# One product of three pairs instead of one pair and then two, in the attention loop of an audio tower

## The chip, the cores and the metric

The kernel runs on one core of a Trainium2 chip. The metric is the device time of one execution in microseconds. Five engines work side by side: TensorE (PE, with its weight loads PEld), VectorE (DVE), ScalarE (ACT), GpSimd (POOL) and SyncE (SP), which issues transfers. They are ordered among each other by semaphores alone.

## The reference

The input x is 4 x 750 x 64 in float32. Three blocks follow each other:

- A local window of 9 rows: additive scores `tanh(q + k + b) . v` over the window, a softmax, a weighted sum. 742 rows are left.
- Attention over all 742 rows of a batch: layer norm, q, k and v, scores with a relative bias from a table, softmax, scale, product with v, projection, a second layer norm, a residual sum.
- A mixture of 8 experts with the two largest gates per row: layer norm, gate logits, softmax, top 2, then for each expert `gelu(x W1 + b1) W2 + b2`, weighted and summed, and a residual sum.

```
attn = softmax(einsum('bnc,bmc->bnm', q, k) + rel_bias) * scale
out  = layernorm(einsum('bnm,bmc->bnc', attn, v) @ proj_w + proj_b)
```

## The kernel before

The 742 rows of a batch are padded to 756 and cut into 6 tiles of 126 rows (NT = 6, P = 126). There are 4 batches (B), so the attention loop of every engine runs over n = 0 to 23, one tile of queries per step. All 8 PSUM banks have fixed users: banks 0 to 3 take the scores, 4 and 5 the transposed probabilities, 6 the value products and what is around them, 7 the half steps and the gate work.

One tile of queries goes through four engines. PE writes two score matmuls (scores, L1200 to L1214). DVE adds the bias and takes the row maximum (L669). ACT takes the exponential with the row sum (probs, L929). PE transposes the six chunks of keys (probs_up, L1216 to L1227), and ACT copies them out of PSUM into pT in two instructions (probs_out, L938). Three tiles of queries make a group g (GT = 3, eight groups). When a group's pT is complete, PE multiplies it with the values (values, L1229). The six key chunks are accumulated in bank 6, even chunks into partitions 0 to 63, odd ones into 64 to 127; chunks 2p and 2p+1 make a pair. ACT copies the sums out (sums_out, L947), PE transposes them (values_rows, L1244), and DVE adds the two halves (attention_out, L679).

PE's order is written out by hand in the loop at L1284. An iteration n issues probs_up(n), scores(n + 2), and then whatever is filed under n: a half step for the keys and queries of batches 2 and 3 (n = 4 to 15, L1158), value_rows for the values of the next batch (n = 4, 10, 13, L1140), and gate work of finished batches (post, L1254, filed in PE_POST at L221). The product of group g = n // 3 - 1 is issued in two parts: one pair at n % 3 == 1 and two at n % 3 == 2. The last group, 7, is issued whole behind the loop at L1333, followed by values_rows of group 6 and the feed-forward loop.

The waits that bear on this: values waits for pT (pT_ev), for bank 6 to be read (o_read) and, with the first pair alone, for v_ev, the count of value tiles that DVE has moved from bank 6 to vals (values_biased, L605). The semaphore pv_mm rises with the last matmul of a product and releases sums_out, and with at least g - 1 of it ACT may overwrite pT. post(b, 1) waits for ACT's copy nS of post(b, 0). post(b, 3) waits for cw_done, the end of DVE's top-2 softmax of the gates (DVE_POST at L225, L764). probs_up(n) waits for both copies of n - 1.

Of the kernel before, what the change touches and what calls it, by code (L numbers as in the profile page):

```python
# [15 lines left out]
NT = -(-NW // P)  # L16
# [20 lines left out]
GT = 3  # L37
NG = B * NT // GT
# [4 lines left out]
def at_least(eng, sem, value):  # L43

    if isinstance(value, int) and value <= 0:
        return
    eng.wait_ge(sem, value)
# [11 lines left out]
def audio_tower(nc, xrow, xcol, w_qry, w_key, tok_v, tok_b, ln1_g, ln1_b, qkv_w, qkv_b, rtable, scale,  # L59
# [5 lines left out]
    with ExitStack() as ctx:  # L65
# [3 lines left out]
        def sem(name):  # L69
            return ctx.enter_context(nc.semaphore(name))  # L70
# [5 lines left out]
        def f32(t):  # L76
# [110 lines left out]
        hT_mm, hF_ev, k_mm, k_out, v_mm, v_ev = (  # L187
            sem("hT_mm"), sem("hF_ev"), sem("k_mm"), sem("k_out"), sem("v_mm"),
            sem("v_ev"))
        q_mm, q_out, s_mm, s_max, p_done = (sem("q_mm"), sem("q_out"), sem("s_mm"),  # L190
                                               sem("s_max"), sem("p_done"))
        pT_mm, pT_ev, pv_mm, oT_ev, o_mm = sem("pT_mm"), sem("pT_ev"), sem("pv_mm"), sem("oT_ev"), sem("o_mm")
# [801 lines left out]
        def _(pe):  # L994
# [92 lines left out]
            def window_out(b):  # L1087
                j, hf = b // 2, b % 2
                pe.wait_ge(awT_ev, b + 1)
                if b == 0:  # L1090
                    pe.wait_ge(xrow_in, 2 * B * 16)
                if b == 3:
                    pe.wait_ge(h0_out, 3)
                for i in range(NT):
                    last = i == NT - 1
                    ins = mm(ps[0:P, OUT[b], C * i:C * i + C], awT[:, hf, i, :], xr[0:P, j, i, hf, :], start=True,  # L1096
                             stop=last)
                    if not last:
                        ins = mm(ps[0:P, OUT[b], C * i:C * i + C], awE[:, hf, i, :], xr[0:P, j, i + 1, hf, :],  # L1099
                                 start=False, stop=True)  # L1100
                ins.then_inc(tok_mm, 1)
# [38 lines left out]
            def value_rows(b):  # L1140

                if b == 0:
                    pe.wait_ge(prep_dve, 7)
                if b == 1:
                    pe.wait_ge(q_out, 2)
                if b >= 2:
                    pe.wait_ge(half_l, low_copies(6 * (b - 2) + 1))
                    pe.wait_ge(o_read, b)
                for i in range(NT):
                    tile = slice(P * i, P * i + P)  # L1150
                    if b < 2:
                        x, w = hF[0:C, b, tile], wvp[0:C, :]
                    else:
                        x, w = f32(hS[:, b - 2, tile]), wvp[:, :]
                    ins = mm(ps[0:P, 6, C * i:C * i + C], x, w, start=True, stop=True)  # L1155
                ins.then_inc(v_mm, 1)

            def half_step(u):  # L1158

                b, kind, h = 2 + u // 6, u % 6 // 2, u % 2  # L1160
                if u == 0:
                    pe.wait_ge(q_out, 2)
                    pe.wait_ge(prep_dve, 9)
                if u > 0:
                    pe.wait_ge(*((half_h, high_copies(u - 1)) if (u - 1) % 6 in (2, 3) else (half_l, low_copies(u - 1))))
                if kind == 0:
                    pe.wait_ge(n1_pool, b)
                    for i in range(3):
                        ins = tp(ps[:, 7, P * i:P * i + P],
                                 n1[:, b % 2, 3 * h + i, :, :].rearrange("p d c -> p (d c)"), ident[0:P, 0:P])  # L1170
                else:
                    n, x = 2 - kind, hS[:, b - 2, HALF * h:HALF * h + HALF]
                    ins = split_mm(ps[:, 7, 0:HALF], [(wqk_h[:, n, :], x), (wqk_l[:, n, :], x)])
                ins.then_inc(half_mm, 1)
# [25 lines left out]
            def scores(n):  # L1200
                b, i = n // NT, n % NT
                at_least(pe, s_max, n - 1)
                if i == 0 and b < 2:
                    pe.wait_ge(k_out, b + 1)
                    pe.wait_ge(q_out, b + 1)
                if n == 1:
                    pe.wait_ge(f_copied, 2)
                if i == 0 and b >= 2:
                    pe.wait_ge(half_l, low_copies(6 * (b - 1) - 1))
                for h in range(2):  # L1210
                    rows = slice(C * h, C * h + C)
                    ins = mm(ps[0:P, 2 * (i % 2) + h, 0:MH + 1], qS[b][rows, P * i:P * i + P],  # L1212
                             kS[rows, b, (MH - 1) * h:(MH - 1) * h + MH + 1], start=True, stop=True)
                ins.then_inc(s_mm, 1)  # L1214

            def probs_up(n):  # L1216
                i = n
                pe.wait_ge(p_done, n + 1)
                if n == 0:
                    pe.wait_ge(awT_ev, B)  # L1220
                    pe.wait_ge(edge_set, 2)
                at_least(pe, pT_ev, 2 * n)
                for m in range(NT):
                    ins = tp(ps[0:P, 4 + m // 3, P * (m % 3):P * (m % 3) + P], pr[:, i % 2, P * m:P * m + P],  # L1224
                             ident[0:P, 0:P])
                    if m % 3 == 2:
                        ins.then_inc(pT_mm, 1)  # L1227

            def values(g, *pairs):  # L1229
                b = g // 2  # L1230
                pe.wait_ge(pT_ev, 2 * GT * (g + 1))
                bank = 4 if g == NG - 1 else 6
                if bank == 6:
                    at_least(pe, o_read, g)
                if pairs[0] == 0:
                    pe.wait_ge(v_ev, (2, 2, 3, 4, 4, 4, 4, 4)[g])
                for m in (2 * p + side for p in pairs for side in range(2)):
                    side = C * (m % 2)
                    ins = mm(ps[side:side + C, bank, 0:GT * P], vals[:, b, m, :],  # L1239
                             pT[:, g % 2, m, :, :].rearrange("p t n -> p (t n)"), start=(m < 2), stop=(m >= NT - 2))  # L1240
                if m == NT - 1:
                    ins.then_inc(pv_mm, 1)

            def values_rows(g):  # L1244
                pe.wait_ge(oT_ev, g + 1)
                if g == NG - 1:
                    pe.wait_ge(o_read, g)
                for t in range(GT):
                    ins = tp(ps[0:P, 6, 128 * t:128 * t + 128], oT[:, P * t:P * t + P], ident[:, :])
                ins.then_inc(o_mm, 1)  # L1250
# [33 lines left out]
            for n in range(B * NT):  # L1284
                probs_up(n)
                if n + 2 < B * NT:
                    scores(n + 2)
                if n == 0:
                    window_out(3)
                    value_rows(0)  # L1290
                if n in SECOND:
                    {"rows": rows_up, "keys": keys, "queries": queries}[SECOND[n]](1)
                if n in VALUES:
                    value_rows(VALUES[n])
                if n in HALVES:
                    half_step(HALVES[n])
                for b, step in PE_POST.get(n - 0.5, ()):
                    post(b, step)
                if n % GT == 0 and n >= 2 * GT:
                    values_rows(n // GT - 2)  # L1300
                if n % GT == 1 and n > GT:
                    values(n // GT - 1, 0)
                if n % GT == 2 and n > GT:
                    values(n // GT - 1, 1, 2)
                for b, step in PE_POST.get(n, ()):
                    post(b, step)

# [17 lines left out]
            def y_rows(n):  # L1325
# [4 lines left out]
                    ins = tp(ps[0:P, 6, 128 * t:128 * t + 128], yg[n % 2][:, 0, P * t:P * t + P], ident[:, :])  # L1330
                ins.then_inc(yT_mm, 1)

            values(NG - 1, 0, 1, 2)  # L1333
            values_rows(NG - 2)
            pe.wait_ge(s_max, B * NT)
            for k in range(KC + LAG + 2):
# [48 lines left out]
```

## Time and profile before

| what | value |
|---|---|
| median of 3 runs (lowest, highest) | 213.84 us (212.36, 214.07) |
| the profiled execution: time, span | 213.98 us, 212.1 us |
| TensorE busy | 189.9 us, 90% |
| VectorE busy | 129.5 us, 61% |
| ScalarE busy | 119.9 us, 57% |
| GpSimd busy | 63.3 us, 30% |
| value product (L1239), busy | 21.1 us |
| mean granted clock of TensorE | 0.969 |

The span is the time between the first and the last record on the core; the time of an execution holds a little more around it. A busy TensorE is not one at its peak. Each float32 matmul of the program appears as two records, so a pair of chunks (two matmuls) is four records and two pairs are eight. The granted clock is 1.00 where TensorE ran at 2.4 GHz and 0.50 where it ran at 1.2 GHz.

### The profile page before, as it was taken

Reading aid. Unit: us, or ns where it says so; the run is one execution under the profiler, and the core shown is the slowest. Engines: PE = TensorE matmul, PEld = TensorE weight load, DVE = VectorE, ACT = ScalarE, POOL = GpSimd, SP = SyncE. Lnnn points to the kernel's source line nnn. Section 1 sums busy time; section 2 is a strip of 40 time slices with the busy share of each in tenths; the row PEclk is TensorE's granted clock in tenths of the full one; section 3 lists DMA queues with packets and bytes.
Section 4 is the critical chain, followed back from the end, with each engine's and each line's share of the span. In section 5 each row is a group of like instructions: output and inputs, shape, how many; then the busy total and the mean of one; then the engine's idle time right before and its main releaser. Section 6 shows DMA issues by size and latency. Waiting matters only on the chain.

```text
span 212.1 us, 3338 instructions
## 1 busy us (share of the span) xinstructions
PE 189.9 (90%) x1087; PEld 104.2 (49%) x1087; DVE 129.5 (61%) x392; ACT 119.9 (57%) x236; POOL 63.3 (30%) x84
## 2 busy tenths in 40 slices
PE   6989899699969999999999499999769999999961
PEld 6544385487736646464565165345214544443410
DVE  4299778666683646576556944873982385533451
ACT  0378583455475776575765553574934587465620
POOL 3000004024079400720070207039622315234531
PEclk9999999999999999999999888899997999999997
DMA  4234156000000000000000077019200194177101
GB/s 116 60 74 81 17 156 126 0 3 2 0 3 0 0 3 0 3 0 3 0 0 2 5 152 143 2 41 217 39 3 0 40 208 88 40 156 138 36 3 36
DMA packets 17027, 10.58 MB, mean 50 GB/s; under 512 B 11380, under 2 KB 16628, under 8 KB 17010
## 3 DMA queue, kind: packets, MB, share of 16 engines
q1 hardware_dynamic: 16530, 10.34, 23.0%
q8 instruction: 9, 0.15, 0.3%
q10 hardware_dynamic: 480, 0.03, 0.2%
q14 instruction: 8, 0.07, 0.1%
HBM read 9.51 MB, written 0.86 MB: 49 GB/s over the span
## 4 chain that ended last, share of the span: by engine, by line
PE 75%; DVE 13%; ACT 4%; issue 4%; POOL 1%; POOLq 0%; DVEq 0%; ACTq 0%
PE ps L1314 14%; PE ps L1322 9%; PE ps L1239 9%; PE ps L1212 8%; PE ps L1224 7%; PE ps L1044 5%; PE ps L1009 3%; PE ps L1096 3%; DVE ts L669 3%; PE ps L1273 2%; PE ps L1099 2%; PE ps L1155 2%; PE ps L1178 2%; PE ps L1330 2%; PE ps L1265 1%
## 5 line engine op out<-in xcount | busy, mean ns | idle before, releaser
L990 ACT ACTIVATE ts<-ps,b1s 128x378 f32<-128x378 f32 x64 | 33.1, 577 | 27.9 <-PE ps L1314 27.7
L669 DVE CUSTOM_DVE_ANT_0 ts<-ps,hankel 126x742 f32<-126x742 f32 x24 | 22.3, 930 | 25.3 <-PE ps L1212 25.2
L1314 PE MATMUL ps<-nS,w1s 64*128 64x378 f32 x128 | 36.4, 535 | 0.0
L935 ACT ACTIVATE xT<-ts,nmax 126x742 f32<-126x742 f32 x24 | 21.8, 910 | 13.9 <-DVE nmax L669 13.7
L1322 PE MATMUL ps<-ts,w2s 128*64 128x378 f32 x128 | 24.9, 502 | 3.4 <-DVE kbuf L804 2.2
L1224 PE MATMUL ps<-ident,xT 126*126 126x126 f32 x144 | 20.7, 282 | 2.4 <-ACT pT L943 2.4
L943 ACT ACTIVATE pT<-ps 126x378 f32<-126x378 f32 x48 | 20.6, 479 | 3.7 <-PE ps L1224 3.5
L1314 PEld LDWEIGHTS ps<-nS,w1s 64*128 64x128 f32 x128 | 14.7, 194 | 15.4 <-issue 6.2
L1239 PE MATMUL ps<-pT,vals 126*64 126x378 f32 x96 | 21.1, 560 | 1.1 <-DVE vals L610 1.1
L1212 PE MATMUL ps<-kS,qk 64*126 64x372 f32 x96 | 21.7, 523 | 0.3
L1224 PEld LDWEIGHTS ps<-ident,xT 126*126 126x126 f32 x144 | 16.0, 143 | 11.9 <-ACT xT L935 6.6
L370 POOL TENSOR_TENSOR ln<-ln,half_neg 126x6 f32<-126x6 f32 (+1 forms) x3 | 5.5, 1846 | 50.4 <-DVE ln L567 50.4
L423 POOL TENSOR_TENSOR ln<-ln,half_neg 126x6 f32<-126x6 f32 x4 | 5.3, 1330 | 38.0 <-DVE ln L711 38.0
L341 DVE TENSOR_TENSOR ts<-qbuf,kbuf 128x765 f32<-128x765 f32 x18 | 16.0, 946 | 1.0 <-ACT kbuf L848 1.0
L437 POOL TENSOR_TENSOR kbuf<-kbuf 128x378 f32<-128x378 f32 x12 | 10.8, 900 | 18.3 <-DVE kbuf L804 17.5
L437 POOL TENSOR_TENSOR ts<-ts 128x378 f32<-128x378 f32 x12 | 10.8, 902 | 17.8 <-DVE ts L804 17.3
L1322 PEld LDWEIGHTS ps<-ts,w2s 128*64 128x64 f32 x128 | 7.6, 135 | 16.8 <-issue 15.5
L860 ACT ACTIVATE ts<-ts 128x765 f32<-128x765 f32 (+1 forms) x14 | 13.5, 1013 | 1.9 <-DVE ts L341 1.9
L1044 PE MATMUL ps<-ts,v 128*64 128x378 f32 x72 | 12.6, 489 | 0.8 <-ACT ts L860 0.7
L1239 PEld LDWEIGHTS ps<-pT,vals 126*64 126x64 f32 x96 | 6.4, 149 | 8.9 <-issue 8.3
L429 POOL TENSOR_TENSOR ln<-ln,half_neg 126x6 f32<-126x6 f32 x4 | 5.3, 1332 | 16.8 <-DVE ln L567 16.8
L804 DVE SCALAR_TENSOR_TENSOR ts<-ps,b2c,qk 128x378 f32<-128x378 f32 x8 | 4.9, 607 | 7.8 <-PE ps L1322 7.7
(170 smaller groups left out, 303.1 us busy)
## 6 DMA issues: line engine op xcount, KB each, us to landing
gb<-gate_rows SPq DMA_DIRECT2D x8, 378.0 KB, 6.0
qk<-gate_rows SPq DMA_DIRECT2D x8, 378.0 KB, 6.2
xT<-in_x_columns SPq DMA_DIRECT2D x2, 375.0 KB, 3.6
hankel<-table_ext SPq DMA_DIRECT2D x1, 675.3 KB
xr<-in_x SPq DMA_DIRECT2D x4, 157.5 KB
out<-h SPq DMA_DIRECT2D x4, 157.5 KB
w1s<-in_L_ffn_W SPq DMA_DIRECT2D x2, 256.0 KB
w2s<-in_L_ffn_W SPq DMA_DIRECT2D x1, 256.0 KB
```

The costliest lines, as they stand in the source:

```text
L341: return eng.tensor_tensor(ts[:, k % TS, r, :].rearrange("p (g i) -> p g i", i=WIN), q, key.to_broadcast([128, GROUPS, WIN]), ALU.add)
L437: ins = nc.gpsimd.tensor_tensor(yg[n % 2][:, 0, :], yg[n % 2][:, 0, :], yg[n % 2][:, q, :], ALU.add)
L669: nc.vector.tensor_tensor_reduce(out=sc[:, i % 2, :].rearrange("p (h m) -> p h m", h=2), in0=s, in1=bias, scale=-1.0, scalar=BIG, op0=ALU. ...
L935: nc.scalar.activation(pr[:, i % 2, 0:NW], sc[:, i % 2, :], ACT.Exp, bias=nmax[:, i % 2:i % 2 + 1], scale=-1.0, accum_out=rsum[:, i:i + 1] ...
L943: nc.scalar.activation(pT[:, g % 2, 3 * h:3 * h + 3, t, :], ps[0:P, 4 + h, 0:HALF].rearrange("p (m n) -> p m n", n=P), ACT.Copy).then_inc( ...
L990: nc.scalar.activation(ge[:, k % RG, :], ps[:, k % 4, 0:HALF], ACT.Gelu, bias=b1s[:, k % E:k % E + 1]).then_inc(gelu_done, 1)
L1044: ins = mm(ps[C * h:C * h + C, 2 * j, 0:HALF], v9[:, res, :], ts[:, k % TS, r, c0:c0 + HALF], start=res == 0, stop=res == WIN - 1)
L1212: ins = mm(ps[0:P, 2 * (i % 2) + h, 0:MH + 1], qS[b][rows, P * i:P * i + P], kS[rows, b, (MH - 1) * h:(MH - 1) * h + MH + 1], start=True, ...
L1224: ins = tp(ps[0:P, 4 + m // 3, P * (m % 3):P * (m % 3) + P], pr[:, i % 2, P * m:P * m + P], ident[0:P, 0:P])
L1239: ins = mm(ps[side:side + C, bank, 0:GT * P], vals[:, b, m, :], pT[:, g % 2, m, :, :].rearrange("p t n -> p (t n)"), start=(m < 2), stop=( ...
L1314: mm(ps[:, k % 4, 0:HALF], w1s[rows, e, :], nS[rows, b, HALF * hf:HALF * hf + HALF], start=True, stop=True).then_inc(up_mm, 1)
L1322: mm(ps[side:side + C, 4 + k // 2 % 2, 0:HALF], w2s[:, k % E, :], ge[:, k % RG, :], start=True, stop=True).then_inc(down_mm, 1)
```

## The change

The function values loses its list of pairs and always issues all six chunks, with the wait for v_ev each time. The call at n % 3 == 1 is gone, the call at n % 3 == 2 issues the whole product. The call behind the loop, for group 7, issues what it did.

```diff
-            def values(g, *pairs):
+            def values(g):
                 b = g // 2
                 pe.wait_ge(pT_ev, 2 * GT * (g + 1))
                 bank = 4 if g == NG - 1 else 6
                 if bank == 6:
                     at_least(pe, o_read, g)
-                if pairs[0] == 0:
-                    pe.wait_ge(v_ev, (2, 2, 3, 4, 4, 4, 4, 4)[g])
-                for m in (2 * p + side for p in pairs for side in range(2)):
+                pe.wait_ge(v_ev, (2, 2, 3, 4, 4, 4, 4, 4)[g])
+                for m in range(NT):
                     side = C * (m % 2)
                     ins = mm(ps[side:side + C, bank, 0:GT * P], vals[:, b, m, :],
                              pT[:, g % 2, m, :, :].rearrange("p t n -> p (t n)"), start=(m < 2), stop=(m >= NT - 2))
-                if m == NT - 1:
-                    ins.then_inc(pv_mm, 1)
+                ins.then_inc(pv_mm, 1)
...
-                if n % GT == 1 and n > GT:
-                    values(n // GT - 1, 0)
                 if n % GT == 2 and n > GT:
-                    values(n // GT - 1, 1, 2)
+                    values(n // GT - 1)
...
-            values(NG - 1, 0, 1, 2)
+            values(NG - 1)
```

## Rows read from the trace of the kernel before

**Rows 1.** The page: busy us by engine, and the chain that ended last by engine.

```profile
PE 189.9 (90%) x1087; PEld 104.2 (49%) x1087; DVE 129.5 (61%) x392; ACT 119.9 (57%) x236; POOL 63.3 (30%) x84
...
PE 75%; DVE 13%; ACT 4%; issue 4%; POOL 1%; POOLq 0%; DVEq 0%; ACTq 0%
```

**Rows 2.** Timeline of PE (start us, us, engine line), n = 7 to 9.

```profile
75.29 0.86 PE L1239 MATMUL ps<-pT,vals 126*64 126x378 f32 x4
76.08 0.86 PE L1224 MATMUL ps<-ident,xT 126*126 126x126 f32 x6
...
78.23 1.49 PE L1239 MATMUL ps<-pT,vals 126*64 126x378 f32 x8
79.66 0.86 PE L1224 MATMUL ps<-ident,xT 126*126 126x126 f32 x6
```

**Rows 3.** Timeline of PE, n = 4, 10, 13; in brackets idle us, releaser.

```profile
66.48 0.86 PE L1239 MATMUL ps<-pT,vals 126*64 126x378 f32 x4 [0.27 <-DVE vals L610]
...
86.21 0.86 PE L1239 MATMUL ps<-pT,vals 126*64 126x378 f32 x4 [0.52 <-DVE vals L610]
...
96.75 0.86 PE L1239 MATMUL ps<-pT,vals 126*64 126x378 f32 x4 [0.34 <-DVE vals L610]
```

**Rows 4.** Timeline of ACT, n = 7.

```profile
73.06 0.58 ACT L905 ACTIVATE kS<-ps,qkc 128x378 f32<-128x378 f32 x1 [0.77 <-PE ps L1000]
...
74.43 0.85 ACT L943 ACTIVATE pT<-ps 126x378 f32<-126x378 f32 x2
```

**Rows 5.** Timeline of PE, then of ACT, n = 16.

```profile
105.29 0.54 PE L1265 MATMUL ps<-ident,n 126*128 126x126 f32 x3
105.76 0.86 PE L1239 MATMUL ps<-pT,vals 126*64 126x378 f32 x4
106.55 0.54 PE L1265 MATMUL ps<-ident,n 126*128 126x126 f32 x3
...
105.87 0.49 ACT L957 ACTIVATE nS<-ps 128x378 f32<-128x378 f32 x1 [0.28 <-PE ps L1265]
```

**Rows 6.** Timeline of PE, of DVE, of ACT, n = 18 to 20.

```profile
114.69 0.86 PE L1239 MATMUL ps<-pT,vals 126*64 126x378 f32 x4
115.73 0.84 PE L1224 MATMUL ps<-ident,xT 126*126 126x126 f32 x6 [0.18 <-ACT pT L943]
...
120.14 0.27 PE L1278 MATMUL ps<-ident,cws 126*72 126x126 f32 x1 [2.74 <-DVE cws L764]
120.34 2.57 PE L1239 MATMUL ps<-pT,vals 126*64 126x378 f32 x8
...
112.86 0.93 DVE L669 CUSTOM_DVE_ANT_0 ts<-ps,hankel 126x742 f32<-126x742 f32 x1 [1.70 <-PE ps L1212]
...
117.47 0.93 DVE L669 CUSTOM_DVE_ANT_0 ts<-ps,hankel 126x742 f32<-126x742 f32 x1
...
119.75 0.25 DVE L764 TENSOR_TENSOR cws<-pt 126x48 f32<-126x48 f32 x1
...
114.75 0.84 ACT L943 ACTIVATE pT<-ps 126x378 f32<-126x378 f32 x2
```

**Rows 7.** Timeline of PE, then of ACT, n = 22 to the last products.

```profile
126.94 0.86 PE L1239 MATMUL ps<-pT,vals 126*64 126x378 f32 x4
128.20 0.84 PE L1224 MATMUL ps<-ident,xT 126*126 126x126 f32 x6 [0.41 <-ACT pT L943]
...
130.38 5.09 PE L1239 MATMUL ps<-pT,vals 126*64 126x378 f32 x20
135.40 0.55 PE L1249 MATMUL ps<-ident,oT 128*126 128x128 f32 x3
...
127.21 0.85 ACT L943 ACTIVATE pT<-ps 126x378 f32<-126x378 f32 x2
```

**Rows 8.** Windows: us, busy of PE, PEld, DVE, ACT, POOL, PEclk, DMA share, GB/s.

```profile
117.50:120.00 2.50, 0.00 (x0) 0.00 (x0) 2.29 (x11) 1.56 (x4) 1.53 (x2) 1.00 0.00 0
120.60:124.00 3.40, 3.40 (x14) 1.62 (x10) 1.82 (x9) 1.79 (x5) 0.00 (x0) 0.50 0.13 19
124.10:130.80 6.70, 6.29 (x47) 4.36 (x47) 2.90 (x7) 4.05 (x10) 2.58 (x3) 1.00 1.07 222
131.00:134.20 3.20, 3.20 (x12) 1.21 (x10) 2.85 (x11) 1.40 (x3) 1.37 (x2) 0.50 0.03 5
```

## The prediction

> **What bounds the kernel now.** I read the busy shares first: TensorE (PE) is busy for 189.9 us of 212.1 [rows 1]. The chain of waits says what that is worth: three quarters of the chain that ended last are PE, and the rest is split, VectorE (DVE) first [rows 1]. So an edit of PE's order counts wherever PE is not waiting for somebody, and is free where it is. The question is therefore asked iteration by iteration, with n as in the loop of L1284: which of the seven first pairs (n = 4, 7, 10, 13, 16, 19, 22) stand in PE's own time, and which stand in a wait? All durations below come from the profiled execution, 213.98 us. The median of the runs shown is 213.84, so the two are taken as one kernel; the three runs reach from 212.36 to 214.07.
>
> **What a pair costs.** The change adds no instruction and removes none but the waits that the second call repeated. It moves one pair of matmuls (four records) per group from the end of iteration 3j+1 to the middle of 3j+2. A pair alone takes 0.79 us from its start to the next operation (76.08 - 75.29), two pairs take 1.43 (79.66 - 78.23) [rows 2]. So a second pair adds 0.64 and entering and leaving costs 0.15; I take 2.07 for three pairs. A moved pair saves 0.79 where it was and costs 0.64 where it goes. The Trainium skill says in "TensorE: Matmul & The Clock Gate", section "Step-by-step: what each phase is for", that the drain of one matmul overlaps the fill of the next. By that rule alone joining is worth nothing, every moved pair costs 0.79 again, and the sum below would be 7 x 0.15 = 1.05 higher; the rows differ, and the sum goes by them.
>
> **n = 4, 10, 13: pairs behind a wait.** There value_rows runs in the same iteration and the pair waits for DVE to read bank 6 (v_ev, L1236). PE stands idle 0.27, 0.52 and 0.34 [rows 3]. Back-to-back groups overlap by 0.07 in the records (75.29 + 0.86 against 76.08), so these gaps are worth 0.34, 0.59 and 0.41: 1.34 in all. After the change the wait is passed an iteration later, behind six transposes, two score matmuls and a half step, some 2 us after DVE is done. It vanishes. Next the transposes of n+1 are wanted; ACT has long copied those of n. What is late next is DVE's reading of value_rows itself, and that is covered by those same 2 us.
>
> **n = 7: an exposed ACT.** Without its pair PE comes to n = 8 at 76.08 - 0.79 = 75.29. By then everything has moved up by 0.34 (n = 4) and 0.15 (first join): 74.80. ACT's copies of the transposes end at 74.43 + 0.85 = 75.28 [rows 4], moved up 0.49 too: 74.79, plus the step from ACT to PE, which is 0.14 elsewhere (114.75 + 0.84 to 115.73) [rows 6]. PE waits 0.13. Up to n = 15 this makes 1.34 + 4 x 0.15 - 0.13 = 1.81 us gained.
>
> **n = 16: the pair covered a copy.** post(0,0) is followed by the pair, and then post(0,1) waits for ACT's copy nS. That copy starts at 105.87 and takes 0.49: 106.36, plus 0.14 gives 106.50. With the pair PE came at 106.55 [rows 5]. Taking the pair away gains 0.05, not 0.79, and the product of n = 17 costs 0.64 more. Gain left: 1.81 + 0.05 - 0.64 = 1.22.
>
> **n = 19 and 20: the pair stood in a free place.** DVE now sets the time: scores(20) released it at 112.86, then it works without a break (softmax passes, moments of batch 1, the late pass at 117.47) to cws at 119.75, and PE waits 2.74 us for it at 120.14 [rows 6]. The pair at 114.69 cost nothing, for PE waited anyway. The chain starts 1.22 earlier with scores(20), so the gain survives it, but behind it three pairs run instead of two: 0.64 more. Left: 0.58. The idle time grows to about 1.0 ahead of n = 20 and 2.8 ahead of post(0,3).
>
> **n = 22 and 23: the same once more.** PE waits 0.41 for ACT's copy (127.21 + 0.85) at 128.20, and the pair at 126.94 is done by 127.73 [rows 7]. It stood in the wait and cost nothing. Afterwards six pairs run where five did (5.09 us): 0.64 more. Left: 0.58 - 0.64 = -0.06. The final product of group 7 is as before. No other queue is touched: the moved matmuls issue no DMA, SP and POOL wait for none of them; ACT's sums_out and its pT copies wait for the last pair only, which stands at the same place. The feed-forward part starts behind the last product, on the same chain, so the difference passes through.
>
> **The clock.** The records show the granted clock at half from 120.6 to 124.0, after PE's 2.5 us of idleness, and again from 131.0 to 134.2, where PE had been busy or nearly so, but with transposes and the small gate products [rows 8]. That is 1.2 GHz against 2.4. Two pairs took 2.57 us instead of 1.49 there [rows 2, 6], five pairs 5.09 instead of 1.49 + 3 x 0.64 = 3.41: one fall costs 1.1 to 1.7 us, more than every term above. The change makes PE's stretches without a product longer: from the end of scores(23) to the products at 130.38 one pair stood in the middle [rows 7], and now none does. At n = 16 a wait of 0.7 us comes to the same kind of stretch. In the other direction the products stand closer together.
>
> **The sum.** +0.06 us on 213.98, with the falls of the clock as they are: 214.0. Bounds of the terms: the joins between 0 and 0.15 each (nearest rows both) give +0.06 to about +1.1; the ACT exposure of n = 7 between 0 and 0.5 (PE's wait of n = 23 is 0.41), repeated where I see none, another 0.5.
>
> **Rivals.**
> First, slower: the clock falls once more, in n = 16 to 17 or in n = 22 to 23. For it: the lengthened stretches, and a fall already there with one pair still inside. Against: n = 10 and 13 have long stretches without a product too, and kept the full clock. It costs 1.7: 215.7; twice, 217.4. It decides as soon as any row from 104 on is at half where it was full. Chance 0.28, of which about half is over 1%.
> Second, faster: the fall at 131 does not come, or the one at 120.6 lands on the idle time instead of the work. Then 214.0 - 1.7 = 212.3. The longer unbroken product speaks for it, the emptier stretch ahead of it against. Chance 0.13. The Trainium skill's same page, section "Loop structure matters more than you think", has it that back-to-back matmuls stay warm and a wait before every matmul makes them cold. It can be called on for both of these rivals.
> Third, faster: the moved pairs do not come on the path at n = 17, 20 and 23, because the next stage waits for DVE. Then the waits and seven joins count whole: 1.34 + 1.05 = 2.4, 211.6. Against it: PE is busy without a gap from 130.38 to the start of the feed-forward part. Chance 0.05.
> My forecast has 0.48, smaller mishaps of either sign (ACT exposed in several iterations, a fall moved in part) 0.06.
>
> **The numbers.** One per cent, about what a measurement here tells from no change, is 2.1 us. Faster by more needs the third rival or a missing fall and some luck: 0.08. Slower by more needs an extra fall with the join worth little, or two falls: 0.17. Within: 0.75. The range goes from the second rival's 212.3 to 216.0, a bit over one extra fall.
>
> **What would show it.** No wait for DVE's vals line ahead of a product; 2.07 us for a product of three pairs at full clock; a new wait of about 0.7 at post(0,1) and of 1.0 ahead of the transposes of n = 20; values(3) ending 1.8 us earlier, the gate transposes of n = 20 1.2 earlier, the last product within 0.2 of 135.40. Wrong would be: half clock in other places than around 120 to 124 and 131 to 134, or waits for ACT ahead of the transposes in n = 5, 11 or 14.

## The result, and the profile after

The changed kernel takes 212.10 us (median of 14 executions, 210.10 to 214.56) against 212.81 for the kernel before in the same series (14 executions, 212.27 to 214.07). The ratio is 0.9938, with a 95% interval of 0.991 to 0.9965: 0.6% faster. The forecast was 214.0, and 212.3 was the lower end of its range. That was a change of +0.06 us on 213.98. The measured time lies 1.9 us below the forecast and 0.2 us below the range.

Ratios leave out executions more than 1.5% above the fastest of the same kernel, which drops 5 of the 14 here (213.89 to 214.56), none of before, and up to 8 of 12 in an experiment, while medians in this text are over all executions. Over everything measured in this study the two orders are closer than the ratio says: 27 executions of the changed order have a mean of 212.54 and a median of 212.00, 83 of the order before a mean of 212.78 and a median of 212.79. The means differ by 0.24 us, and the standard error of that difference is 0.26 (the single times scatter by 1.3 and 0.8), so over all executions a gain is not shown. The changed order has two groups, around 211.9 and around 214.2, and one execution between 210 and 211 in each series.

The page of the changed kernel: the span, busy us by engine, and TensorE's granted clock in 40 slices of 5.2 us.

```profile
span 209.7 us, 3332 instructions
...
PE 186.4 (89%) x1087; PEld 104.0 (50%) x1087; DVE 129.7 (62%) x392; ACT 119.1 (57%) x236; POOL 63.2 (30%) x84
...
PEclk9999999999999999999999588899999999999998
```

This answers to [rows 1]: the same 1087 matmuls on PE, busy 3.5 us less. The profiled execution took 211.49 us against 213.98, that is 2.5 less, more than the medians differ.

The timeline of PE in the changed kernel (start us, us, engine line; in brackets idle us and what ended it), from the first value product to the last:

```profile
67.27 2.13 PE L1238 MATMUL ps<-pT,vals 126*64 126x378 f32 x12
69.32 0.86 PE L1224 MATMUL ps<-ident,xT 126*126 126x126 f32 x6
...
73.96 0.83 PE L1224 MATMUL ps<-ident,xT 126*126 126x126 f32 x6
...
103.29 0.54 PE L1263 MATMUL ps<-ident,n 126*128 126x126 f32 x3 [0.58 <-ACT nS L957]
...
113.11 0.84 PE L1224 MATMUL ps<-ident,xT 126*126 126x126 f32 x6 [0.97 <-ACT pT L943]
...
117.50 0.40 PE L1276 MATMUL ps<-ident,cws 126*72 126x126 f32 x1 [2.73 <-DVE cws L764]
117.83 4.05 PE L1238 MATMUL ps<-pT,vals 126*64 126x378 f32 x12
121.81 1.11 PE L1224 MATMUL ps<-ident,xT 126*126 126x126 f32 x6
...
126.86 0.84 PE L1224 MATMUL ps<-ident,xT 126*126 126x126 f32 x6 [1.19 <-ACT pT L943]
...
129.03 5.72 PE L1238 MATMUL ps<-pT,vals 126*64 126x378 f32 x24
134.69 0.55 PE L1247 MATMUL ps<-ident,oT 128*126 128x128 f32 x3
```

A product of three pairs takes 2.05 us from its start to the next operation (67.27 to 69.32). The waits for DVE's vals of [rows 3] are gone. The new waits are where the prediction had them: 0.58 at post(0,1), 0.97 ahead of probs_up(20). Ahead of probs_up(23) the wait of 0.41 [rows 7] has grown to 1.19, since the pair no longer stands in it. But the product behind the long wait takes 4.05 us, twice its price at full clock.

To compare kernels I take the start of the transposes of each n, less that of n = 4, the last point ahead of the first value product. This takes out what differs between executions in the first 62 us (n = 4 starts at 62.82 before and at 62.00 after, with no change in the program up to there).

| start from n = 4, us | before | changed | e1 | e2 | e3 | e4 | e8 | e6 |
|---|---|---|---|---|---|---|---|---|
| n = 5 | 4.45 | 3.23 | 3.23 | 4.45 | 3.23 | 4.45 | 3.23 | 3.23 |
| n = 8 | 13.26 | 11.96 | 11.96 | 13.26 | 11.97 | 13.26 | 11.96 | 11.97 |
| n = 9 | 16.84 | 16.15 | 16.15 | 16.84 | 16.15 | 16.84 | 16.15 | 16.15 |
| n = 12 | 27.69 | 26.11 | 26.11 | 27.69 | 26.11 | 27.69 | 26.10 | 26.11 |
| n = 16 | 40.70 | 38.40 | 38.40 | 40.70 | 38.40 | 40.70 | 38.39 | 38.40 |
| n = 18 | 48.31 | 46.50 | 46.00 | 48.80 | 46.50 | 48.31 | 46.50 | 45.86 |
| cws transpose (n = 20) | 57.32 | 55.50 | 55.02 | 57.82 | 55.42 | 57.23 | 55.42 | 54.87 |
| n = 21 | 60.02 | 59.81 | 58.06 | 62.12 | 57.71 | 58.88 | 57.71 | 55.07 |
| n = 23 | 65.38 | 64.86 | 64.18 | 67.22 | 62.52 | 63.69 | 62.51 | 61.00 |
| feed-forward start | 73.05 | 73.17 | 70.16 | 75.53 | 70.77 | 69.67 | 69.12 | 65.74 |

So the changed order is 2.30 us ahead at n = 16, 1.82 at the cws transpose, and has given all of it back at the feed-forward start: +0.12. The 2.4 us by which its span is shorter are not in the attention. 0.8 are the first 62 us, and the other 1.7 lie behind: from the feed-forward start to the end of the span it is 76.2 us before (212.1 - 135.87) and 74.5 after (209.7 - 135.17). The 0.8 arise at the very start, in the first matmuls with the weights wq, here in the kernel before and then in the changed one:

```profile
5.47 2.68 PE L1009 MATMUL ps<-xT,wq 128*128 128x378 f32 x4
5.46 1.86 PE L1009 MATMUL ps<-xT,wq 128*128 128x378 f32 x4
```

The same four records take 1.51 us a little later in both. The program is the same up to there, so this is a difference of the two executions and not of the order. A clock that came up later in the first would look like this, but the profile has the granted clock at 1.00 there in both, so it is not shown.

Windows of the changed kernel (us, busy of PE, PEld, DVE, ACT, POOL, PEclk, DMA share, GB/s):

```profile
115.60:122.10 6.50, 4.60 (x15) 1.68 (x16) 3.97 (x18) 3.21 (x8) 0.89 (x2) 0.50 0.11 38
129.40:132.50 3.10, 3.10 (x12) 1.22 (x10) 2.65 (x10) 0.00 (x0) 1.62 (x2) 0.50 0.01 3
132.70:155.50 22.80, 20.73 (x109) 9.26 (x105) 16.41 (x71) 15.85 (x30) 9.85 (x11) 1.00 0.34 70
157.20:161.40 4.20, 4.20 (x24) 1.73 (x25) 1.52 (x3) 2.35 (x5) 2.55 (x3) 1.00 0.00 0
```

and one window of the kernel before, in the feed-forward loop,

```profile
158.30:161.40 3.10, 3.10 (x12) 1.18 (x8) 0.61 (x1) 0.68 (x2) 2.18 (x3) 0.50 0.00 0
```

and the wait ahead of it, in the kernel before and then in the changed one:

```profile
157.85 1.27 PE L1322 MATMUL ps<-ts,w2s 128*64 128x378 f32 x4 [1.55 <-DVE kbuf L804]
157.13 0.86 PE L1318 MATMUL ps<-ts,w2s 128*64 128x378 f32 x4 [1.62 <-DVE kbuf L804]
```

The kernel before ran at half clock from 158.2 to 161.6, behind a wait of 1.55 us for DVE. The changed kernel waited as long in the same place (1.62) and kept its clock. At n = 20 it was the other way round: its half clock lasted from 115.5 to 122.4, where before it lasted from 120.6 to 124 [rows 8].

### The profile page after: what moved, and what is told of

It reads as the page before. It is cut to its first block, busy times and chain, and to the rows that moved or that the text cites. A ratio compares the mean times of both kernels' runs of the same rounds, so it can differ in the third digit from the quotient of the medians.

```text
span 209.7 us, 3332 instructions
## 1 busy us (share of the span) xinstructions
PE 186.4 (89%) x1087; PEld 104.0 (50%) x1087; DVE 129.7 (62%) x392; ACT 119.1 (57%) x236; POOL 63.2 (30%) x84
## 4 chain that ended last, share of the span: by engine, by line
PE 78%; DVE 11%; ACT 4%; issue 3%; POOL 1%; POOLq 0%; DVEq 0%; ACTq 0%
PE ps L1310 13%; PE ps L1238 9%; PE ps L1318 9%; PE ps L1212 8%; PE ps L1224 7%; PE ps L1044 5%; PE ps L1096 3%; PE ps L1009 3%; PE ps L1155 3%; PE ps L1271 2%; PE ps L1099 2%; PE ps L1178 2%; DVE ts L669 2%; PE ps L1000 2%; PE ps L1326 2%
## 5 line engine op out<-in xcount | busy, mean ns | idle before, releaser
L1310 PE MATMUL ps<-nS,w1s 64*128 64x378 f32 x128 | 35.2, 514 | 0.0
L1224 PE MATMUL ps<-ident,xT 126*126 126x126 f32 x144 | 20.2, 277 | 4.1 <-ACT pT L943 4.0
L1238 PE MATMUL ps<-pT,vals 126*64 126x378 f32 x96 | 20.4, 573 | 0.0
L1238 PEld LDWEIGHTS ps<-pT,vals 126*64 126x64 f32 x96 | 7.2, 157 | 9.1 <-issue 8.0
L950 ACT ACTIVATE oT<-ps 128x378 f32<-128x378 f32 x8 | 3.9, 486 | 10.8 <-PE ps L1238 10.8
## 6 DMA issues: line engine op xcount, KB each, us to landing
xr<-in_x SPq DMA_DIRECT2D x4, 157.5 KB
out<-h SPq DMA_DIRECT2D x4, 157.5 KB
```

The source lines that it names most:

```text
L1310: mm(ps[:, k % 4, 0:HALF], w1s[rows, e, :], nS[rows, b, HALF * hf:HALF * hf + HALF], start=True, stop=True).then_inc(up_mm, 1)
```

## The experiments

The theory after the result had three parts. The early moves (n = 4, 7, 10, 13) gain 2.3 us, the late ones (n = 16, 19, 22) lose about as much. What they lose is partly the matmuls themselves, 0.64 for each pair, and partly the clock behind the long wait. And the measured 0.6% come from how often the clock falls in an execution, not from the order. Its rivals: a steady gain of the new order, late moves that are harmless, and waits that cost what they cost at any clock.

**e1: the early groups alone.**

```diff
-                if n % GT == 1 and n > GT:
-                    values(n // GT - 1, 0)
-                if n % GT == 2 and n > GT:
-                    values(n // GT - 1, 1, 2)
+                if n % GT == 1 and n > GT and n // GT - 1 not in WHOLE_2:
+                    values(n // GT - 1, *((0, 1, 2) if n // GT - 1 in WHOLE_1 else (0,)))
+                if n % GT == 2 and n > GT and n // GT - 1 not in WHOLE_1:
+                    values(n // GT - 1, *((0, 1, 2) if n // GT - 1 in WHOLE_2 else (1, 2)))
```

with WHOLE_1 = () and WHOLE_2 = (0, 1, 2, 3).

> Groups 0 to 3 in one run at n % 3 == 2, groups 4 to 6 split as before. Theory (each move is worth what stood behind the pair: the early ones are gains, the late ones losses): the start of n = 16 came 2.3 us earlier in the changed kernel, and nothing is given back later, so 2.3 us faster than before, ratio 0.989. Rival (the measured gain comes from where the clock falls, not from the order of the early products): within 0.5 us of before. Second rival (the late moves are harmless): the same as the changed kernel, 0.7 to 1.3 faster.

Measured: 211.41 us (6 executions, 210.99 to 211.85) against 212.91, ratio 0.9927 (0.9902 to 0.9952). The table shows the 2.30 us at n = 16, and 2.89 at the feed-forward start. But in the time of the whole kernel only 1.5 us arrive. Its trace runs at half clock from 150.7 to 157.5 in the feed-forward loop and from 116.5 to 123.4 in the attention. So the early part of the theory holds where it is placed, and "nothing is given back later" was wrong.

**e2: the late groups alone**, WHOLE_2 = (4, 5, 6).

> Groups 4 to 6 in one run, groups 0 to 3 split as before. Theory: slower than before by three exposed pairs, 3 x 0.64 less 0.1, so 1.8 us, and up to 1.0 more where the product of group 5 runs at half clock: 214.6 to 215.6. Rival (late moves are harmless, the feed-forward part waits for DVE anyway): within 0.4 us of before. Rival (joins are what counts): 0.3 faster.

Measured: 215.63 us over 12 executions (212.24 to 217.46), against 212.91; the ratio is 1.002 (0.9975 to 1.0066), and as it rests on four of the twelve it says little here. The median is at the upper end of what was expected, 214.6 to 215.6. Until n = 16 it is the kernel before to 0.01 us, and from there it loses 0.49 by n = 18 and 2.48 by the feed-forward start (75.53 - 73.05). The timeline of its PE:

```profile
114.87 0.83 PE L1224 MATMUL ps<-ident,xT 126*126 126x126 f32 x6 [0.97 <-ACT pT L943]
...
119.28 0.40 PE L1279 MATMUL ps<-ident,cws 126*72 126x126 f32 x1 [2.75 <-DVE cws L764]
119.60 4.05 PE L1239 MATMUL ps<-pT,vals 126*64 126x378 f32 x12
```

The same three rows as in the changed kernel. The late moves are not harmless; -2.89 of e1 and +2.48 of e2 add to -0.41, where the changed kernel has +0.12. These three traces do not have their half clocks in the same places; that this makes the difference of 0.5 is likely and not shown.

**e5: the changed order once more**, WHOLE_2 = (0, 1, 2, 3, 4, 5, 6).

> The changed kernel once more, beside the others. Theory: its difference to before is that of e1 and e2 added, about -0.1 to -1.0 us, and its runs lie in groups about 1.7 us apart, by how often the clock fell. Rival (a steady gain): one group of runs 1.3 us under those of before.

Measured: 211.88 us (13 executions, 210.55 to 214.59), ratio 0.9946 (0.9918 to 0.9974). The executions are in two groups again: nine up to 212.25 and four from 213.79. They lie 2.3 us apart and not 1.7, and the median is 1.03 under that of before, just beyond what was expected. The profiled one took 214.05, and its iterations start where those of the changed kernel do, to 0.03 us up to n = 21. This time it does lose the clock in the feed-forward loop:

```profile
117.00:123.00 6.00, 4.64 (x15) 1.71 (x16) 3.48 (x14) 2.91 (x8) 0.36 (x2) 0.50 0.03 7
131.00:134.00 3.00, 3.00 (x12) 1.21 (x10) 2.66 (x10) 0.12 (x1) 1.15 (x2) 0.50 0.01 3
158.00:161.00 3.00, 2.75 (x8) 1.17 (x10) 1.24 (x3) 0.00 (x0) 2.32 (x3) 0.50 0.00 0
```

Its wait there is the same 1.62 us:

```profile
158.25 1.53 PE L1323 MATMUL ps<-ts,w2s 128*64 128x378 f32 x4 [1.62 <-DVE kbuf L804]
```

So the same order of work is found once with the fall at 158 and once without it: that fall is no property of the order. The two executions are 2.5 us apart (211.49 and 214.05), and not all of that is the fall. The second takes 1.46 us more from the feed-forward start to the end of the span (75.96 against 74.50) and 0.26 more in the attention, and it is 0.85 us late already at n = 4 (62.85 against 62.00), all of it from the first matmuls with wq, which begin 0.22 us later and take 2.50 us against 1.86. In the whole set, the changed order's executions near 211.9 have 12 to 14 us at half clock but for one of 16 (twice the missing share of the mean granted clock, times the span), and those near 214.2 have 16 to 20.

**e3: the idle time of the changed order filled.** Filled means that PE is given matmuls that nobody reads. They are real work for it. This edit stands on the changed order, WHOLE_2 = (0, 1, 2, 3, 4, 5, 6).

```diff
+            def busy_work(bank, count):
+                for _ in range(count):
+                    mm(ps[:, bank, 0:HALF], ident[:, :], kS[:, 0, 0:HALF], start=True, stop=True)
...
                 else:
+                    if b == 0:
+                        busy_work(7, 3)
                     pe.wait_ge(cw_done, b + 1)
...
             for n in range(B * NT):
+                if n == 20:
+                    pe.wait_ge(lg_read, 1)
+                    busy_work(7, 1)
                 probs_up(n)
```

> The changed order with idle time of PE filled: one product of 128 x 378 that nobody reads into bank 7 ahead of probs_up(20), and three ahead of the wait for cw_done (work is added, the result is the same). Theory (the late groups lose their early gain to the clock that falls in these waits, 4.05 us for three pairs where 2.05 is the full-clock price): no half clock between n = 20 and 22, the start of n = 21 about 2.2 us earlier from n = 4 than in the changed kernel (57.6 instead of 59.8), 1.7 to 2.2 us off the time: about 210. Rival (the waits are the price, not the clock): the same time as the changed kernel, 212.

**e4: the order of before, with the three products ahead of cw_done alone.**

> The order of before with the same three idle products ahead of the wait for cw_done. Theory: two pairs at full clock instead of half, and the transposes behind them, 1.6 us: about 211.2. Between this kernel and e3 only the move of the pairs is left at full clock, and e3 should be 0.5 us faster, by the 1.8 us that the changed kernel is ahead at n = 20, less 0.64 in n = 20 and 0.64 at the end. Rival (the changed order has a gain of its own of 1.3): e3 ahead of e4 by 1.3 or more.

**e8: as e3, and busy_work(6, 1) ahead of probs_up(23), and busy_work(7, 2) ahead of down(14)**, each behind a wait that makes its bank free.

> As e3, and one more idle product into bank 6 ahead of probs_up(23), and two into bank 7 where PE waits some 1.6 us for DVE around 155 us in the feed-forward loop (ahead of down(14)). Theory (the spread of the times comes from falls there): no half clock from n = 20 to the end of the feed-forward loop, another 1.6 us each for the last product and for the feed-forward loop where these had fallen, about 208; and a narrow group of times. Rival: waits there are set by DVE and a faster PE waits longer, so no gain over e3.

Measured: e3 209.86 (10 executions, 207.61 to 212.62), ratio 0.985 (0.9811 to 0.989); e4 210.04 (4, 208.98 to 210.28), 0.9887 (0.9826 to 0.9947); e8 209.14 (4, 207.56 to 210.26), 0.9849 (0.9768 to 0.9929); before in this series 212.63. Added work makes both orders faster, e4 by 2.6 us against before and e3 by 2.2 against the changed kernel. e3 came as expected. e4 gained more than the 1.6 that was expected, and e8 stayed 1 us above its 208. Windows of e8:

```profile
115.00:123.00 8.00, 7.45 (x43) 4.08 (x43) 6.04 (x22) 5.13 (x12) 1.52 (x2) 1.00 0.26 62
123.00:134.00 11.00, 10.04 (x64) 5.71 (x64) 7.61 (x34) 6.44 (x15) 4.15 (x4) 1.00 0.51 100
134.00:165.00 31.00, 28.68 (x148) 13.26 (x145) 18.72 (x66) 17.77 (x35) 14.40 (x16) 1.00 0.30 62
```

and its product behind the wait, in the timeline of PE:

```profile
114.72 2.17 PE L1218 MATMUL ps<-kS,ident 128*128 128x378 f32 x6
117.44 0.30 PE L1285 MATMUL ps<-ident,cws 126*72 126x126 f32 x1 [0.55 <-DVE cws L764]
117.67 2.13 PE L1243 MATMUL ps<-pT,vals 126*64 126x378 f32 x12
```

The waits for DVE end where they did (cws at 55.42 from n = 4, 55.50 without the filling), and the product takes 2.13 instead of 4.05. The wait costs what it costs; the clock behind it costs 2.1 us on top, by n = 21 (59.81 - 57.71). e4 shows the same for the order before: 1.14 (60.02 - 58.88). There the three idle products also took away the fall at 131, 10 us behind them: the last ten matmuls take 3.40 us instead of 5.09 [rows 7].

```profile
120.34 1.49 PE L1243 MATMUL ps<-pT,vals 126*64 126x378 f32 x8
...
128.74 3.40 PE L1243 MATMUL ps<-pT,vals 126*64 126x378 f32 x20
```

The traces of e4 and e8 have no half clock in the attention at all, and there the move of the pairs is left alone: 69.12 against 69.67 at the feed-forward start, 0.55 us for the changed order. (e8 has two more fillings in the attention than e4; they stand in waits, for its n = 20 starts at 51.11, as without them.) That is the 0.5 that was expected of this comparison (I had written it down for e3, whose clock fell once more, from 127.4 to 130.8). By time the two orders cannot be told apart: e3 209.86 and e8 209.14 against 210.04 of e4, with groups 2 us apart. The narrow group that I expected of e8 did not come.

**e9: as e4, and busy_work(7, 2) ahead of down(14).**

> As e4, with the two idle products ahead of down(14). Theory: 0.5 to 1.7 us faster than e4, by how often e4 falls there, about 210.3, and a narrower group. The fall inside the last product stays. Rival: the same as e4.

Measured: 212.78 (4 executions, 209.06 to 213.25), no gain over e4: three of the four are at 212.78 or above. In its trace the clock had fallen ahead of the filled wait, in a stretch with shorter waits, and the filling then delayed the work by running at half clock itself. The window, and the two idle products (four records) in the timeline of PE:

```profile
149.50:159.00 9.50, 9.25 (x23) 3.57 (x22) 5.50 (x19) 2.46 (x6) 2.11 (x3) 0.50 0.01 2
```

```profile
155.29 2.89 PE L1218 MATMUL ps<-kS,ident 128*128 128x378 f32 x4
158.11 1.53 PE L1328 MATMUL ps<-ts,w2s 128*64 128x378 f32 x4
```

Two products that take 1.5 at full clock take 2.9 here. DVE had finished what down(14) waits for at 156.04, and down(14) began at 158.11. In this one trace, then, a filling that begins at half clock costs about 2 us.

**e13: one filling only, ahead of probs_up(20).**

> The changed order with one idle product of 128 x 378 in the wait ahead of probs_up(20), none in the wait for cw_done. Theory (the pair taken out of n = 19 empties PE ahead of the long wait, so the fall comes earlier and lasts through the whole product): with the gap filled the time from the cws transpose to n = 21 is about 3.5 us instead of 4.3, 0.6 to 1.0 us off the time. Rival (the long wait alone brings the fall, and how long it lasts is chance): the same 4.3 and the same time as the changed kernel, about 212.

```profile
118.27 0.40 PE L1283 MATMUL ps<-ident,cws 126*72 126x126 f32 x1 [2.73 <-DVE cws L764]
118.59 4.05 PE L1243 MATMUL ps<-pT,vals 126*64 126x378 f32 x12
```

Measured: 212.53 (10 executions, 209.82 to 214.95), ratio 0.9945 (0.9902 to 0.9988). The product takes 4.05 again, and n = 21 starts 4.31 behind the cws transpose, as in the changed kernel. The rival was right, as far as one trace goes: closing the gap of 0.97 us ahead of n = 20 does not shorten the half clock. e1 shows the same from the other side: with the pair in place at n = 19, its half clock lasts 6.8 us too. Why it lasts 3.4 us in the kernel before, behind the same wait, stays open.

**e14: the kernel before once more.**

> The kernel before once more, for a second trace. Theory (where the clock falls varies between executions of one program): the starts of all iterations up to the wait for cw_done are the same to 0.03 us from n = 4, and only stretches with half clock differ; the fall behind n = 20 costs between 1.6 and 2.5 us by n = 22. Rival (the placement of the falls belongs to the order of the work): half clock again just at 120.6 to 124, 131 to 134 and 158 to 161.

Measured: 212.85 (10 executions, 211.03 to 213.68), ratio 0.9986 (0.9954 to 1.0018). All iterations up to the cws transpose start where they did, to 0.02 us. The half clocks lie at 120.3 to 123.7, 130.6 to 134.0 and 157.9 to 161.3 in this trace, so almost in the same places, and by n = 22 nothing differs (62.89 and 62.91). Here the rival did better than the theory. The kernel before does vary too (executions with 9.7, 13.1 and 17.7 us at half clock are all there), but its two traces do not show how, and the total alone does not give the time: executions with 9.7 and with 17.7 us are both found near 212.8.

**e6: the late groups moved the other way**, WHOLE_2 = (0, 1, 2, 3), WHOLE_1 = (4, 5, 6): products 4 to 6 whole in n = 16, 19 and 22, inside the waits. **e12** is the same order again, and **e11** the same with busy_work(7, 1) in what is left of the wait for cw_done.

> Groups 0 to 3 in one run at n % 3 == 2, groups 4 to 6 in one run at n % 3 == 1, so that the late products stand inside the waits of n = 19 and 22. Theory: the 2.3 us of e1, and 0.15 for the join of group 4, two pairs of group 5 moved out of PE's own time into DVE's wait (1.4, at half clock 2.5) and 0.56 for group 6 (1.43 saved, 2.07 - 0.79 - 0.41 paid): 4.4 to 5.5 us faster than before, 207.3 to 208.4. Rival (DVE and ACT bound the end of the attention, so PE's order there is worth nothing): the same as e1.

> The order of e6 once more, for an interval: groups 0 to 3 whole at n % 3 == 2, groups 4 to 6 whole at n % 3 == 1. Theory: a ratio of 0.970 to 0.978 again, median 207 to 208.

> The order of e6 and one idle product in what is left of the wait for cw_done (1.5 us). Theory: e6 has no half clock between n = 20 and the last product, so nothing is left to gain there: within 0.5 us of e6. Rival (the clock falls there in some executions of e6): 0.5 to 1 us faster in the median.

Measured: e6 207.38 (6 executions, 205.65 to 210.29), ratio 0.9725 (0.9686 to 0.9763); e12 205.75 (6, 205.43 to 207.51), 0.9681 (0.9642 to 0.9721); e11 206.85 (6, 205.73 to 207.96), 0.9711 (0.9673 to 0.9749). This order beats the kernel before by about 3%, and by the medians of all executions (206.99 of 12, 212.00 of 27) the changed one by 2.4%. e6 came as expected, e12 was 1.3 us faster than expected. The timeline of PE in e12:

```profile
111.44 2.13 PE L1239 MATMUL ps<-pT,vals 126*64 126x378 f32 x12
113.50 0.86 PE L1224 MATMUL ps<-ident,xT 126*126 126x126 f32 x6
114.29 0.89 PE L1212 MATMUL ps<-kS,qk 64*126 64x372 f32 x4
116.71 0.27 PE L1279 MATMUL ps<-ident,cws 126*72 126x126 f32 x1 [1.52 <-DVE cws L764]
116.91 0.84 PE L1224 MATMUL ps<-ident,xT 126*126 126x126 f32 x6
...
120.77 2.13 PE L1239 MATMUL ps<-pT,vals 126*64 126x378 f32 x12
...
125.03 2.13 PE L1239 MATMUL ps<-pT,vals 126*64 126x378 f32 x12
127.09 0.55 PE L1249 MATMUL ps<-ident,oT 128*126 128x128 f32 x3
```

and its windows:

```profile
100.00:130.00 30.00, 27.18 (x178) 16.00 (x176) 21.24 (x81) 19.30 (x45) 9.83 (x10) 1.00 0.26 54
130.00:165.00 35.00, 30.32 (x158) 14.03 (x159) 22.45 (x85) 20.55 (x39) 15.24 (x17) 1.00 0.34 71
```

The whole product stands in DVE's wait, which shrinks from 2.73 to 1.52 us. Behind it come the transposes at once, and the clock stays up through the attention. The feed-forward part starts 65.7 us after n = 4 instead of 73.1. A little under half of that gain is the clock: e4, the order of before with its clock up, starts there at 69.7, and e8, with the late products at n % 3 == 2 and the clock up, at 69.1. Of these 7.3 us, 5.5 (e6) to 7.1 (e12) reach the end. Some is lost to DVE: in all three traces PE waits 1.21 us for DVE's attention_out (L686) ahead of the transposes at the start of the feed-forward loop, where the kernel before waits 0.40 for ACT. The trace of e6 also has half clock from 53.1 to 56.5 and from 152.1 to 158.9, that of e12 none until 200.6. Filling the rest of the wait brought nothing: e11 is 1.1 us above e12, of the same series, and 0.5 under e6, with intervals that overlap.

## Why the prediction was wrong, point by point

- **What bounds the kernel**: right. PE's own time decides, except where the cws chain and ACT's copies do. Each of the seven first pairs stood where it was said to stand, in PE's own time or in a wait. What went wrong is what some of them cost, and the time that the sum was put on.
- **The starting value** is the largest part of the miss. The forecast put its sum on 213.98, the profiled execution, and took it as the kernel because the median of three was 213.84. The 14 executions of the same series have a median of 212.81, all 83 one of 212.79: 1.17 of the 1.9 us are there. On 212.81 the same sum gives 212.87. What is left for the change is 0.7 us by the medians and 0.24 by the means of all executions.
- **n = 4, 10, 13** and **the joins**: right in kind, too small in size. The forecast had 1.81 us at n = 16; it was 2.30. Taking the pair out of n = 4 gave 1.22 instead of 1.13, n = 10 1.49 instead of 1.38, n = 13 1.30 instead of 1.20, and each joined product took back 0.58 to 0.61 instead of 0.64. The sizes that I took from the pair alone miss what it does to its neighbours: half-step transposes followed by transposes take 0.38 (64.85 to 65.23 after) where those followed by a product take 0.47, and the transposes behind a product take 0.79 where others take 0.74. So a moved and joined pair gained about 0.3 beyond the wait that it left (at n = 4, 1.22 less 0.34 less 0.58), twice the 0.15 of the sum. The Trainium skill says in "TensorE: Matmul & The Clock Gate", section "Step-by-step: what each phase is for", that the drain of one matmul overlaps the fill of the next. Taken alone, as in the prediction, that makes joining worth nothing, and the 0.3 us measured here are further from it than the sum was.
- **n = 7**: right, 0.66 us off n = 7 (13.26 - 11.96 less 10.36 - 9.72), as worked out.
- **n = 16 to 18**: 0.49 was lost, against 0.59; the new wait of 0.58 is there.
- **n = 19 and 20**: the step of the attention that failed most. The chain of DVE passed the gain on, as said, and the wait stayed 2.73. But I priced the third pair behind it at 0.64, full clock, although [rows 6] showed two pairs there at 2.57. By n = 21 the lead fell from 1.82 to 0.21: 1.61 lost. e3 has the full-clock price: 57.71 - 55.42 = 2.29 against 58.88 - 57.23 = 1.65 in e4, which is 0.64. So the pair was sized rightly and its clock wrongly.
- **n = 22 and 23**: right in what the last product costs. From n = 23 to the feed-forward start the changed kernel takes 8.31 and before 7.67: 0.64.
- **The sum at the end of the attention** was -0.06 us of gain, and the traces have -0.12. This agreement is two errors that cancel, 0.6 too little gained up to n = 18 and 1.0 too little lost at n = 20, less 0.3 regained at n = 22, where the clock was back sooner.
- **"As the falls of the clock are"** is the other step that failed. I took one trace's falls as part of the kernel and passed the attention's difference through. The span of the changed kernel's trace is 2.4 us shorter, with nothing of it in the attention: 0.8 are in the first matmuls with wq and 1.7 behind the feed-forward start. In the changed order the fall at 158 is there in one trace and not in the other, and these two traces differ by 1.46 us behind the feed-forward start; that the groups 2.3 us apart come from it fits with their half clocks, but 0.85 us of the difference of the two traces arose ahead of n = 4. The second rival had the mechanism (a fall that does not come, 212.3), but it placed it at 131 or 120, in the attention, and gave it 0.13. That its time is near the 212.10 measured is chance, since most of the difference is in the starting value. At full clock the changed order is 0.55 us ahead (e8 against e4), which is the part of the gain that the order itself explains. That the rest comes from fewer falls in the feed-forward part fits with the half clock of the changed order's single executions and is not shown; what fixes where the clock falls in an execution stays open.
- **The slower rival** (one more fall in n = 16 to 17 or 22 to 23) did not occur in any trace; the longer half clock is at n = 20. The Trainium skill, in "TensorE: Matmul & The Clock Gate", section "Loop structure matters more than you think", has it that back-to-back matmuls stay warm and that a long wait before every matmul makes them cold; it was weighed for both sides. The traces of e3, e4 and e6 agree with it: behind the filled or shortened wait the product takes 2.13 us (two pairs 1.49 in e4) instead of 4.05 (2.57). e13 and e9 show where a filling is not enough: the product behind still takes 4.05 in e13, and in e9 the filling itself ran at half clock.
- **The third rival** (moved pairs harmless in n = 17, 20, 23): wrong, by e2.

## What to carry to other kernels

Ask of each piece of work on the bounding engine whether it stands in that engine's own time or in a wait, and move work into waits, not out of them. Here the same join was worth 2.3 us ahead of n = 16 and cost 2.5 behind it (1.76 with the clock up, e8 against e4: 2.31 - 0.55), and the order with the early products joined and the late ones in the waits was 3% faster than the kernel before. Work that follows a long wait must be priced at the clock that the rows show there. Take the time that a forecast starts from out of many executions: here the median of three was 1.0 us above that of 14. And where a fall of the clock costs more than the edit, look at several traces and at all executions before putting a difference down to the edit.

## What the runs showed of the hardware that I had not expected

- Idle products of 128 x 378 in PE's waits (three in e4, four in e3) made the kernel faster, where they kept the clock at its higher level: 4.05 us became 2.13 for the product behind.
- With 2.7 us of idleness in the same place, the half clock lasted 3.4 us in two traces (before and e14) and 6.8 in the traces of the changed kernel, e1, e2, e5 and e13. It began after the wait in the first two and inside it in the others.
- Executions of one program differ by more than 4 us (210.10 to 214.56 for the changed kernel), in distinct groups with different shares of half clock. Counted from n = 4, the iterations up to the first fall start at the same times to 0.03 us, but n = 4 itself starts up to 1.1 us earlier or later (61.84 in e12, 62.93 in e6).
